# Attention heads stacked in two row groups, with three stacks in flight

## The chip, the cores and the metric

One core of a Trainium2 chip runs the whole program. The metric is the time of one execution in microseconds, as the device reports it; the time given is the median of three runs. The engines are TensorE (PE; its weight loads PEld), VectorE (DVE), ScalarE (ACT), GpSimd (POOL) and SyncE (SP), which here only issues transfers.

## The reference

A decoder of two layers works on 16 sequences of 128 tokens, 128 wide, in float32. Layer 0 is self-attention with 16 heads of 8 and a relative position bias, then a one-head cross-attention with a tanh gate, then a mixture of 16 experts applied four times. Layer 1 is causal self-attention, masked cross-attention (both 16 heads of 8) and a feed-forward block with ternary weights and a short convolution. After each block stand a residual and a layer norm. The change touches the three attentions with 16 heads:

```python
q, k, v = split_heads(x @ Wq + bq), split_heads(x @ Wk + bk), split_heads(x @ Wv + bv)
energy  = einsum('bhqd,bhkd->bhqk', q, k) + bias          # bias: layer 0; causal or given mask: layer 1
att     = softmax(energy * scale, axis=-1)                # scale: 1/(sqrt(C) temp), or head_dim**-0.5
out     = einsum('bhqk,bhkd->bhqd', att, v) -> (B, N, C) @ Wp
```

## The kernel before, in words

Every engine runs its own program, written out by hand and tied to the others by semaphores. The stages follow one another: constants and bias tables; attention of layer 0; cross-attention; the experts (eight sections of half the tokens); the two attentions of layer 1 as one run; the feed-forward block.

**Chunks and steps.** An attention takes four chunks of four sequences; layer 0 has four chunks (n = 0 to 3), layer 1 eight (n = 4 to 11). A step t handles one sequence, in a software pipeline: scores of sequence t, transposed scores and Exp of t - 1, attention times V of t - 2, division of t - 3, output projection, residual and norm statistics of t - 4. The order of the work on each engine is the order of its program, so an instruction that waits holds up all behind it.

**Terms and stacks.** q and k are computed for a chunk at once (`build_*`, one PSUM bank, `pb(6)`, for all builds in turn). For accuracy each is split into three bf16 terms: ScalarE writes the first (L375), DVE subtracts it from the float32 result (L398), POOL makes the second and third (L409, L411). SP stores the terms to DRAM (L312) and reads them back rearranged (L322, twelve transfers of eight partitions each): `stack` holds per head 48 rows, 6 pairs of terms times 8 dimensions, and 80 rows of zeros, so that one matmul with 128 rows gives the sum of six products. Two stacks are in flight. `WHEN` places the builds for chunk n + 1 in the steps of chunk n: q in its first step, k in its second, v in its third.

**A step on TensorE.** `scores` writes 8 heads per half into two PSUM banks: per bank a mask or bias matmul of 512 columns (L437, in layer 0 two of L433), then four heads of 128 columns (L441). DVE takes the negated maximum of each head (L615). The 16 maxima per query are split into two bf16 parts, `nparts`, turned by TensorE (L520), copied (L657) and multiplied with a 0/1 pattern `m_rows` into `mexp`, 128 x 2048 (L661), so that a matmul with ones (L454) subtracts them in the transposed scores (`scores_t`: L454, four heads L458, mask L468 or three bias matmuls L463). Exp (L546) reads those, and attention times V (L531) uses float32 in column groups of 32.

**Starts.** `big` is both the stacks and the weights of the experts, so its unused rows are zeroed before either attention run: by POOL and ScalarE at the start, by ScalarE and DVE after the experts (`zeroed_0`, `zeroed_1`). After the first stack SP loads `x_all` and 22 late weights.

## Time and profile before

| | |
|---|---|
| median of 3 runs | 1279.18 us (1278.93 to 1288.25) |
| profiled execution | 1280.36 us, its span 1278.6 us |
| TensorE busy | 904.3 us, 71% |
| VectorE busy | 652.3 us, 51% |
| ScalarE busy | 539.0 us, 42% |
| GpSimd busy | 203.2 us, 16% |
| mean granted TensorE clock | 0.876 |

Busy shares are means over stages with different limits, so a stage is read from its own stretch: layer 0's attention runs from 58 to 257 us, the experts from 340 to 767, layer 1's attentions from 803 to about 1158, the feed-forward block to the end. In the timeline an engine's idle time before an instruction and what ended it stand in brackets.

### The profile page before, as it was taken

The numbers are of one execution on the slowest core, as the hardware profiler recorded it, in microseconds if no ns is written. First come the engines' busy times: TensorE is split into PE (matmuls) and PEld (weight loads), VectorE is DVE, ScalarE is ACT, GpSimd is POOL, SyncE is SP. The second block draws the span as 40 slices with busy tenths as digits, with TensorE's granted clock in tenths as the row PEclk, the third lists the DMA queues.
The fourth block names the chain that finished last, engine by engine and source line by source line (L and its number), as shares of the span: only waits on it lengthen the run. The fifth ranks groups of instructions, "written<-read, shape, count | busy, mean of one in ns | idle before, by whom it ended". The sixth has DMA issues, their size and how long they took to land.

```text
span 1278.6 us, 23636 instructions
## 1 busy us (share of the span) xinstructions
PE 904.3 (71%) x8077; PEld 718.3 (56%) x8138; DVE 652.3 (51%) x1784; ACT 539.0 (42%) x967; POOL 203.2 (16%) x228
## 2 busy tenths in 40 slices
PE   3187898675299998999898991666776587673443
PEld 1045565433299988899898990444554464451222
DVE  5064576645532313323133251665865677676887
ACT  3122232231166766666576662222322233244642
POOL 8011010000204222242222403110110011000000
PEclk9998898987599999999999995878988998895555
DMA  4852350048113222232222316324423532300000
GB/s 132 125 81 49 48 79 14 1 129 262 42 58 90 72 83 73 75 95 66 81 75 74 102 57 119 53 39 63 70 53 45 82 59 61 41 2 1 0 17 17
DMA packets 106115, 85.71 MB, mean 67 GB/s; under 512 B 10512, under 2 KB 96272, under 8 KB 106000
## 3 DMA queue, kind: packets, MB, share of 16 engines
q1 hardware_dynamic: 101584, 74.71, 27.4%
q0 software_dynamic: 4416, 9.45, 2.6%
q8 instruction: 75, 1.23, 0.4%
q14 instruction: 40, 0.33, 0.1%
HBM read 53.28 MB, written 29.80 MB: 65 GB/s over the span
## 4 chain that ended last, share of the span: by engine, by line
PE 33%; DMA 26%; DVE 14%; POOL 10%; issue 7%; ACT 5%; SPq 5%; ACTq 0%; POOLq 0%; DVEq 0%
DMA big<-parts_k 18%; PE bank L1320 7%; PE bank L1330 7%; SPq L322 5%; POOL slots_x L1144 3%; POOL scratch_b L1152 3%; DMA parts_k<-qkp 3%; DVE x_all L597 2%; PE bank L463 2%; PE bank L458 2%; DMA rest<-slots_x 2%; PE bank L441 2%; PE bank L433 1%; DMA scratch_b<-slots_y,small 1%; PE bank L454 1%
## 5 line engine op out<-in xcount | busy, mean ns | idle before, releaser
L546 ACT ACTIVATE scratch_e<-bank,score_scale 128x1024 f32<-128x1024 f32 x96 | 106.9, 1113 | 318.7 <-PE bank L468 201.2
L615 DVE TENSOR_REDUCE nmax<-bank 128x8 f32<-128x1024 f32 x96 | 117.4, 1223 | 183.7 <-PE bank L441 182.9
L1330 PE MATMUL bank<-big,qkp 128*128 x1472 | 197.8, 278 | 6.7 <-ACT qkp L1352 5.9
L1320 PE MATMUL bank<-qkp 128*128 128x128 f32 x1472 | 198.6, 279 | 5.3 <-ACT qkp L1346 3.4
L1320 PEld LDWEIGHTS bank<-qkp 128*128 128x128 f32 x1472 | 181.7, 194 | 9.2 <-ACT qkp L1346 5.0
L1330 PEld LDWEIGHTS bank<-big,qkp 128*128 128x128 f32 x1472 | 179.8, 193 | 9.7 <-issue 9.5
L1369 DVE COPY qkp<-bank 128x128 f32<-128x128 f32 x184 | 53.4, 290 | 230.5 <-PE bank L1311 200.0
L1346 ACT COPY qkp<-big 128x512 f32 x184 | 113.7, 618 | 81.3 <-issue 63.7
L1352 ACT ACTIVATE qkp<-bank 128x512 f32<-128x512 f32 x184 | 109.0, 592 | 40.4 <-PE bank L1320 31.2
L1144 POOL DMA_INDIRECT slots_x<-scratch_b,small x64 | 62.1, 970 | 205.4 <-DVE small L1272 188.4
L458 PE MATMUL bank<-big 128*128 128x128 bf16 x768 | 79.1, 229 | 8.9 <-DVE mx L661 6.1
L458 PEld LDWEIGHTS bank<-big 128*128 128x128 bf16 x768 | 63.2, 103 | 39.0 <-issue 8.8
L441 PEld LDWEIGHTS bank<-big 128*128 128x128 bf16 x768 | 64.5, 105 | 36.6 <-issue 10.4
L433 PE MATMUL bank<-scratch_b,anti_b 128*128 128x512 bf16 x117 | 39.4, 414 | 60.1 <-DMA big<-parts_k 57.4
L441 PE MATMUL bank<-big 128*128 128x128 bf16 x768 | 81.3, 233 | 0.0
L1152 POOL DMA_INDIRECT scratch_b<-slots_y,small x64 | 60.9, 952 | 111.8 <-DMA slots_y<-scratch_b 56.8
L409 POOL CAST qkp<-rest 128x512 bf16<-128x512 f32 x24 | 14.9, 623 | 394.8 <-DVE rest L398 394.8
L437 PE MATMUL bank<-causal_b,ident_b 128*128 128x512 bf16 x64 | 27.3, 427 | 65.1 <-DMA big<-parts_k 53.4
L1311 PE MATMUL bank<-ident,rest 128*128 128x128 f32 x184 | 51.5, 281 | 28.2 <-DMA rest<-slots_x 27.8
L454 PE MATMUL bank<-mx,ones_b 128*128 128x512 bf16 x154 | 61.3, 398 | 6.7 <-ACT scratch_e L546 4.2
L661 DVE TENSOR_TENSOR mx<-mt_sb,m_rows 128x2048 bf16<-128x2048 bf16 x48 | 58.8, 1225 | 1.6
L437 PE MATMUL bank<-scratch_b,ident_b 128*128 128x512 bf16 x64 | 26.5, 414 | 43.5 <-DMA big<-parts_k 34.5
(254 smaller groups left out, 1473.9 us busy)
## 6 DMA issues: line engine op xcount, KB each, us to landing
rest<-slots_x SPq DMA_DIRECT2D x40, 256.0 KB
big<-parts_q SPq DMA_DIRECT2D x72, 128.0 KB
big<-parts_k SPq DMA_DIRECT2D x72, 128.0 KB
slots_y<-scratch_b SPq DMA_DIRECT2D x20, 256.0 KB
slots_y<-chunks SPq DMA_DIRECT2D x20, 256.0 KB
parts_q<-qkp SPq DMA_DIRECT2D x12, 384.0 KB, 2.5
parts_k<-qkp SPq DMA_DIRECT2D x12, 384.0 KB, 3.5
big<-in_L_ffn_W SPq DMA_DIRECT2D x1, 4096.0 KB, 20.7
```

Of the source, the lines that this page charges most:

```text
L322: sp.dma_start(stack[HD * r:HD * r + HD, p, w, :, :], parts_dram[p][w].ap()[part].rearrange("(h d) t -> d h t", h=H)).then_inc(stacked[p], 16)
L441: mm = pe.matmul(dst[:, P * k:P * k + P], stack[:, p, 0, h, P * j:P * j + P], stack[:, p, 1, h, P * j:P * j + P], start=False, stop=(k == ...
L454: pe.matmul(heads(dst), ones_b[:, :], mexp[:, m0:m0 + 4, :], start=True, stop=False, skip_group_check=True)
L458: pe.matmul(dst[:, P * k:P * k + P], stack[:, p, 1, h, P * j:P * j + P], stack[:, p, 0, h, P * j:P * j + P], start=False, stop=False, skip ...
L546: act.activation(probs[g % 2][:, 1024 * half:1024 * half + 1024], bank[1][:, :], ACT.Exp, scale=score_scale[:, s:s + 1]).then_inc(exp_done, 1)
L615: dve.tensor_reduce(nmax[:, 8 * half:8 * half + 8], heads(bank[0][:, :]), AX.X, ALU.max, negate=True).then_inc(s_free, 1)
L1144: pool.indirect_dma_start(out=slots_x[s % 2], out_offset=bass.IndirectOffsetOnAxis(ap=posi[s % 2][:, t:t + 1], axis=0), in_=tok_x[:, t, :] ...
L1152: pool.indirect_dma_start(out=tok_y[h][:, t, :], out_offset=None, in_=slots_y[h], in_offset=bass.IndirectOffsetOnAxis(ap=posi[h][:, t:t + ...
L1320: mm = pe.matmul(pb(2 + j % 2)[:, P * c:P * c + P], w1_block[j % 2][:, P * c:P * c + P], xsT_sb[j % 2], start=True, stop=True, skip_group_ ...
L1330: mm = pe.matmul(pb(6 + j % 2)[:, 0:D], hT_sb[j % 2][:, P * c:P * c + P], w2_sb[:, bass.ds(e + P * c, D)], start=(c == 0), stop=(c == FC - 1))
L1346: act.copy(w1_block[j % 2], w1_sb[:, bass.ds(e, FF)]).then_inc(w1_copied, 1)
L1352: act.activation(hT_sb[j % 2], pb(2 + j % 2), ACT.Silu).then_inc(h_made, 1)
```

## The change

- **Row groups.** Eight heads lie in rows 0 to 47 of a stack and the other eight in rows 64 to 111. A score matmul reads 48 rows, and matmuls of the two groups alternate, each group writing its own PSUM bank. No row need be zero, so the zeroing is gone.
- **Three stacks** (`NBUF`), and the builds of a chunk are placed by `build_step` five to six steps before its first use; the first two chunks of a run are built ahead of it, v two steps before use.
- **Transfers.** The columns of Wq and Wk are reordered by `by_depth`, so that for one dimension the heads lie side by side in DRAM. The k terms are stored with their copies (six sets of rows instead of three), and eight transfers with runs of 8 KB (three for q and one for k in each row group) fill a stack. SP issues the first two stacks back to back, then `x_all` and the late loads; the load of a chunk's input comes after the stack of the chunk before.
- **Residuals.** ScalarE reads the PSUM bank twice and frees it; POOL does the first subtraction too. POOL adds the row bias of a chunk after the terms of the next.
- **Maxima.** `nparts` is spread so that its transpose has four blocks of rows, two for each row group; `mexp` is 128 x 512, read straight from PSUM, and a pattern in `half_rows` picks the half. In `scores_t` the mask or bias matmuls come first, ahead of the wait for `mexp`.
- **Small things.** The q and k bias of layer 0 is turned by a matmul; POOL reorders the weights of layer 1 ahead of its table work for the experts; `attn_pool` does two chunks of terms before the last gather of the experts.

The lines of `restack`, `scores` and `scores_t` that go are those printed above; here stand the ones that come.

```diff
-Q_TERMS = (0, 0, 0, 1, 1, 2)
-K_TERMS = (0, 1, 2, 0, 1, 0)
+Q_RUNS = ((0, 3), (3, 2), (5, 1))
+K_PARTS = ((0, 0, 3), (1, 3, 2), (2, 5, 1))
+HH = H // 2
+ROWS = 6 * HD
+NBUF = 3
...
-        parts_dram = [[nc.dram_tensor(f"parts_{w}{p}", [3, D, CT], BF16) for w in "qk"] for p in range(2)]
+        q_dram = [nc.dram_tensor(f"parts_q{p}", [3, D, CT], BF16) for p in range(2)]
+        k_dram = [nc.dram_tensor(f"parts_k{p}", [6, D, CT], BF16) for p in range(2)]
...
-        stack = big[:, :].bitcast(BF16).rearrange("p (c w h t) -> p c w h t", c=2, w=2, h=H)
+        stack = big[:, 0:4096 * NBUF].bitcast(BF16).rearrange("p (c w h t) -> p c w h t", c=NBUF, w=2, h=HH)
...
-        mexp = mx[:, :].bitcast(BF16).rearrange("p (h q) -> p h q", h=H)
+        mexp = mx[:, 0:256].bitcast(BF16).rearrange("p (k q) -> p k q", k=4)
...
+        def by_depth(w):
+
+            return w.rearrange("p n (h d) -> p n d h", h=H)
...
-        WHEN = {"x": (0, 0), "q": (0, 1), "k": (1, 0), "v": (2, 0)}
         NORMED = (0, 2 * NCH, 3 * NCH)
+        def build_step(first, n, what):
+
+            i = n - first
+            at = max(CB * i - 6, CB) if n == NCH + 2 else CB * i - 6
+            return {"x": (at, 0), "q": (at, 1), "k": (at + 1, 0), "v": (CB * i - 2, 0)}[what]
...
             def restack(n):
+                p, b = n % 2, n % NBUF
                 if n >= 2:
+                    sp.wait_ge(stacked[(n - 2) % NBUF], 128 * ((n - 2) // NBUF + 1))
+                sp.wait_ge(parts_made[p], 2 * (n // 2) + 1)
+                sp.dma_start(q_dram[p].ap().rearrange("n d t -> d n t"), qkp[:, p, 0, :, :]).then_inc(
+                    parts_stored[p][0], 16)
+                sp.wait_ge(parts_made[p], 2 * (n // 2) + 2)
+                for part, r, copies in K_PARTS:
+                    sp.dma_start(k_dram[p].ap()[r:r + copies].rearrange("n d t -> d n t"),
+                                 over(qkp[:, p, 1, part, :], copies)).then_inc(parts_stored[p][1], 16)
+                if n >= NBUF:
+
+                    sp.wait_ge(st_ready, 2 * CB * (n - NBUF + 1))
+                if n == NCH:
+                    sp.wait_ge(w1_copied, NB * SECTIONS)
+                if n == NCH + 1:
+                    sp.wait_ge(y_ready, NB * SECTIONS)
+                sp.wait_ge(parts_stored[p][0], 16 * (n // 2) + 16)
+                for hh in range(2):
+                    for r, terms in Q_RUNS:
+                        at = 64 * hh + HD * r
+                        sp.dma_start(stack[at:at + HD * terms, b, 0, :, :].rearrange("r h t -> r (h t)"),
+                                     bass.AP(q_dram[p], hh * HH * CT, [[H * CT, HD * terms], [1, HH * CT]])).then_inc(
+                                         stacked[b], 16)
+                sp.wait_ge(parts_stored[p][1], 48 * (n // 2) + 48)
+                for hh in range(2):
+                    sp.dma_start(stack[64 * hh:64 * hh + ROWS, b, 1, :, :].rearrange("r h t -> r (h t)"),
+                                 bass.AP(k_dram[p], hh * HH * CT, [[H * CT, ROWS], [1, HH * CT]])).then_inc(
+                                     stacked[b], 16)
...
             restack(first)
+            restack(first + 1)
             if not first:
-                sp.dma_start(xt[1], a["x_T"][:, CT:2 * CT]).then_inc(t_loaded[1], 16)
                 sp.dma_start(x_all[:, :, :], a["x"].rearrange("b t d -> t b d")).then_inc(x_loaded, 16)
                 late_loads(sp)
-            for n in range(first + 1, last):
+            for n in range(first + 2, last):
+                load(n)
                 restack(n)
-                load(n + 1)
...
-                act.activation(qkp[:, p, w, 0, :], pb(6), ACT.Identity, bias=abias[:, 2 * s + w:2 * s + w + 1]).then_inc(
-                    part1_made, 1)
+                act.activation(qkp[:, p, w, 0, :], pb(6), ACT.Identity, bias=abias[:, 2 * s + w:2 * s + w + 1])
+                act.activation(rest[p][w][:, :], pb(6), ACT.Identity, bias=abias[:, 2 * s + w:2 * s + w + 1]).then_inc(
+                    build_free, 1)
...
-            elif what != "x":
...
-                dve.scalar_tensor_tensor(rest[p][w][:, :], pb(6), abias[:, 2 * s + w:2 * s + w + 1],
-                                         qkp[:, p, w, 0, :], ALU.add, ALU.subtract).then_inc(build_free, 1)
...
+                    pool.tensor_tensor(rest[p][w][:, :], rest[p][w][:, :], qkp[:, p, w, 0, :],
+                                       ALU.subtract).then_inc(rest_made, 1)
+                    pool.wait_ge(rest_made, 2 * n + w + 1)
...
+                dst = [bank[0][:, 512 * b:512 * b + 512] for b in range(2)]
                 for b in range(2):
                     if s == 0:
                         for n in range(2):
+                            m0 = HH * b + 4 * half
+                            pe.matmul(heads(dst[b]), anti_b[:, :], bias_sb[:, 0, n, m0:m0 + 4, :], start=(n == 0),
                                       stop=False, skip_group_check=True)
                     else:
                         row = causal_b[:, :] if s == 1 else mask_neg[:, g % NSEQ, :]
+                        pe.matmul(heads(dst[b]), ident_b[:, :], over(row, 4), start=True, stop=False,
                                   skip_group_check=True)
+                for k in range(4):
+                    for b in range(2):
+                        r = slice(64 * b, 64 * b + ROWS)
+                        mm = pe.matmul(dst[b][:, P * k:P * k + P], stack[r, c, 0, 4 * half + k, P * j:P * j + P],
...
+                dst = [bank[1][:, 512 * b:512 * b + 512] for b in range(2)]
                 for b in range(2):
                     if s == 0:
                         for n in range(3):
+                            m0 = HH * b + 4 * half
+                            pe.matmul(heads(dst[b]), anti_b[:, :], bias_sb[:, 1, n, m0:m0 + 4, :], start=(n == 0),
+                                      stop=False, skip_group_check=True)
                     else:
                         row = causal_b[:, :] if s == 1 else mask_neg[:, g % NSEQ, :]
+                        pe.matmul(heads(dst[b]), row, over(ident_b[:, :], 4), start=True, stop=False,
+                                  skip_group_check=True)
+                pe.wait_ge(mexp_ready, g + 1)
+                for b in range(2):
+                    r = slice(64 * b, 64 * b + 64)
+                    pe.matmul(heads(dst[b]), half_rows[r, half, :], mexp[r, :, :], start=False, stop=False,
+                              skip_group_check=True)
+                for k in range(4):
+                    for b in range(2):
+                        r = slice(64 * b, 64 * b + ROWS)
+                        mm = pe.matmul(dst[b][:, P * k:P * k + P], stack[r, c, 1, 4 * half + k, P * j:P * j + P],
+                                       stack[r, c, 0, 4 * half + k, P * j:P * j + P], start=False, stop=(k == 3),
...
-                    link(dve.tensor_copy(nparts[:, 0:H], nmax[:, :]))
-                    dve.tensor_tensor(nparts[:, H:2 * H], nmax[:, :], nparts[:, 0:H], ALU.subtract).then_inc(
+                    link(dve.tensor_copy(spread[:, :, :, 0:4], blocked))
+                    dve.tensor_tensor(spread[:, :, :, 4:8], blocked, spread[:, :, :, 0:4], ALU.subtract).then_inc(
                         nm_ready, 1)
...
-                    dve.tensor_copy(mt_sb[:, :], pb(7).bitcast(BF16)[:, 0:P]).then_inc(mt_free, 1)
-                    dve.wait_ge(mt_free, t + 1)
                     if t:
                         dve.wait_ge(st_ready, 2 * t)
-                    dve.tensor_tensor(mexp, over(mt_sb[:, :], H), m_rows[:, :, :], ALU.mult).then_inc(mexp_ready, 1)
-                build_at(last, t, 1, lambda *b: build_dve(dve, *b))
+                    dve.tensor_tensor(mexp, over(pb(7).bitcast(BF16)[:, 0:P], 4), along(m_rows[:, :], P),
+                                      ALU.mult).then_inc(mexp_ready, 1)
...
+            for p in range(2):
+                sp.dma_start(xt[p], a["x_T"][:, CT * p:CT * p + CT]).then_inc(t_loaded[p], 16)
...
         def prep_act(act):
+            act.wait_ge(qk_bias_ready, 1)
+            act.copy(abias[:, 0:2], pb(1)[:, 0:2]).then_inc(qk_bias_made, 1)
+            act.wait_ge(qk_bias_made, 1)
             build_first(0, lambda *b: build_act(act, *b))
             act.wait_ge(const_made, CONSTS)
             for i in (1, 3):
                 act.wait_ge(bias_loaded[i], 16)
                 act.copy(*turned(i)).then_inc(bias_turned, 1)
-            act.copy(big[:, 8192:16384].rearrange("p (n d) -> p n d", d=D), over(zero_t[:, :], 64)).then_inc(
-                zeroed_1, 1)
...
-            step(pool.memset(m_rows[:, :, :], 0.0))
-            for n in range(2):
-                step(pool.affine_select(out=m_rows[:, :, :], in_=m_rows[:, :, :], compare_op=ALU.not_equal, fill=1.0,
-                                        base=-H * n, pattern=[[-1, H], [0, P]], channel_multiplier=1))
-            pool.memset(big[:, 0:8192], 0.0).then_inc(zeroed_0, 1)
...
-            attn_pool(pool, NCH, NCH + 1)
+            attn_pool(pool, NCH, NCH + 2)
...
-            act.wait_ge(w1_copied, NB * SECTIONS)
-            act.copy(big[:, 4096:8192].rearrange("p (n d) -> p n d", d=D), over(zero_t[:, :], 32)).then_inc(zeroed_0, 1)
-            act.wait_ge(y_ready, NB * SECTIONS)
-            act.copy(big[:, 12288:16384].rearrange("p (n d) -> p n d", d=D), over(zero_t[:, :], 32)).then_inc(
-                zeroed_1, 1)
...
-            dve.wait_ge(w1_copied, NB * SECTIONS)
-            dve.memset(big[:, 0:4096], 0.0).then_inc(zeroed_0, 1)
             build_first(NCH, lambda *b: build_dve(dve, *b))
-            dve.wait_ge(y_ready, NB * SECTIONS)
-            dve.memset(big[:, 8192:12288], 0.0).then_inc(zeroed_1, 1)

```

## Rows read from the trace of the kernel before

**Rows 1.** Waits of the whole run: engine, line, releaser: us in total, times, longest.

```profile
PE bank L437 <- DMA big<-parts_k: 87.9, 8, 28.5
...
PE bank L433 <- DMA big<-parts_k: 57.4, 4, 38.8
```

**Rows 2.** The chain that ended last, one chunk: start us, us, what.

```profile
862.41 3.52 DMA parts_k<-qkp
...
870.95 18.27 DMA big<-parts_k
```

**Rows 3.** Windows: stretch, length, busy us and instructions by engine, granted clock, DMA share, GB/s.

```profile
148.00:196.00 48.00, 40.60 (x389) 25.98 (x396) 31.23 (x71) 13.14 (x18) 4.80 (x5) 0.93 0.39 61
...
845.00:855.00 10.00, 9.26 (x89) 6.50 (x90) 4.69 (x10) 3.56 (x5) 0.00 (x0) 0.78 0.00 0
...
870.00:875.00 5.00, 4.12 (x60) 2.75 (x59) 4.83 (x10) 2.25 (x3) 0.00 (x0) 1.00 0.58 68
...
885.00:889.00 4.00, 0.00 (x0) 0.00 (x0) 0.00 (x0) 0.00 (x0) 0.00 (x0) 0.50 0.31 40
...
978.00:1024.00 46.00, 31.19 (x349) 22.11 (x353) 29.19 (x66) 13.62 (x19) 4.81 (x5) 0.87 0.39 58
```

**Rows 4.** Timeline, layer 1: start us, us, engine, line, operation [idle before, releaser].

```profile
802.91 0.61 PE L437 MATMUL bank<-causal_b,ident_b 128*128 128x512 bf16 x1 [28.48 <-DMA big<-parts_k]
...
868.61 1.23 DVE L615 TENSOR_REDUCE nmax<-bank 128x8 f32<-128x1024 f32 x1 [0.29 <-PE bank L441]
...
871.76 0.39 PE L437 MATMUL bank<-causal_b,ident_b 128*128 128x512 bf16 x1
...
977.89 0.61 PE L437 MATMUL bank<-scratch_b,ident_b 128*128 128x512 bf16 x1 [9.78 <-DMA big<-parts_k]
...
1005.53 0.39 PE L437 MATMUL bank<-scratch_b,ident_b 128*128 128x512 bf16 x1
...
1006.62 1.23 DVE L615 TENSOR_REDUCE nmax<-bank 128x8 f32<-128x1024 f32 x1
...
1007.29 0.38 PE L454 MATMUL bank<-mx,ones_b 128*128 128x512 bf16 x1
...
1007.50 0.39 PE L458 MATMUL bank<-big 128*128 128x128 bf16 x4
...
1011.64 1.08 PE L531 MATMUL bank<-scratch_e,vpad 128*32 128x128 f32 x32
...
1107.63 0.61 PE L437 MATMUL bank<-scratch_b,ident_b 128*128 128x512 bf16 x1 [7.32 <-DMA big<-parts_k]
```

**Rows 5.** Groups by line, 800 to 1108: count | busy us, mean ns of one | idle before.

```profile
L661 DVE TENSOR_TENSOR mx<-mt_sb,m_rows 128x2048 bf16<-128x2048 bf16 x28 | 34.3, 1225 | 1.0
...
L411 POOL TENSOR_TENSOR qkp<-rest,qkp 128x512 bf16<-128x512 f32 x14 | 16.2, 1156 | 1.1
...
L398 DVE SCALAR_TENSOR_TENSOR rest<-bank,abias,qkp 128x512 f32<-128x512 f32 x14 | 10.4, 744 | 1.5 <-ACT qkp L375 1.5
...
L375 ACT ACTIVATE qkp<-bank,abias 128x512 bf16<-128x512 f32 x14 | 9.6, 683 | 5.8 <-PE bank L352 5.8
```

**Rows 6.** Timeline: the layer norm's four scalings, alone and beside POOL.

```profile
255.26 1.49 DVE L597 TENSOR_SCALAR x_all<-x_all,lnv 128x128 f32<-128x128 f32 x4
...
900.23 2.50 DVE L597 TENSOR_SCALAR x_all<-x_all,lnv 128x128 f32<-128x128 f32 x4
```

**Rows 7.** Windows, the bias rows' loads (columns as in rows 3).

```profile
20.00:26.00 6.00, 0.00 (x0) 0.00 (x0) 4.40 (x5) 3.49 (x1) 5.84 (x7) 1.00 0.84 260
```

**Rows 8.** Timeline of the start.

```profile
6.25 1.81 POOL L789 MEMSET m_rows<- 128x2048 bf16 x1
...
12.44 6.92 POOL L793 MEMSET big<- 128x8192 f32 x1
...
22.51 7.66 ACT L753 COPY scratch_b<-scratch_e 128x2048 bf16<-128x2048 bf16 x2 [6.11 <-POOL zero_t L799]
...
58.11 1.01 PE L433 MATMUL bank<-scratch_b,anti_b 128*128 128x512 bf16 x2 [38.80 <-DMA big<-parts_k]
```

More of the change, by code:

```diff
@@ L154, in decoder @@
         parts_stored = [sem2(f"parts_stored{p}_") for p in range(2)]
-        stacked = sem2("stacked")
+        stacked = [sem(f"stacked{b}") for b in range(NBUF)]
         bias_added = sem("bias_added")
@@ L293, in build_first @@
                 build(n, what)
+            for what in BUILD[n // NCH][:-1]:
+                build(n + 1, what)
         def attn_sp(sp, first, last):
@@ L351, in build_pe @@
                     pe.wait_ge(t_loaded[p], 16 * (c // 2) + 16)
-                mm = pe.matmul(pb(6), wq, xt[p], start=True, stop=True)
+                mm = pe.matmul(pb(6), w_depth[:, 2 * s, :], xt[p], start=True, stop=True)
             elif what == "k":
@@ L355, in build_pe @@
                     pe.wait_ge(t_loaded[p], 16 * (NIT + c // 2) + 16)
-                mm = pe.matmul(pb(6), wk, ct[p] if s == 2 else xt[p], start=True, stop=True)
+                mm = pe.matmul(pb(6), w_depth[:, 2 * s + 1, :], ct[p] if s == 2 else xt[p], start=True, stop=True)
             else:
@@ L412, in attn_pool @@
                                        ALU.subtract).then_inc(parts_made[p], 1)
[L413 to L417 removed]
+                for m in [n - 1] * (n > first) + [n] * (n == last - 1):
+                    s, c = m // NCH, m % NCH
+                    if s != 1:
+                        if m == 0:
+                            pool.wait_ge(x_loaded, 16)
+                        pool.tensor_tensor(xc[c], xc[c], over(row_bias[:, s, :], CB), ALU.add).then_inc(bias_added, 1)
         def attn_pe(pe, first, last, beside=lambda step: None):
@@ L446, in scores_t @@
             def scores_t(g, half):
-                s, p, j = g // NSEQ, g // CB % 2, g % CB
+                s, c, j = g // NSEQ, g // CB % NBUF, g % CB
                 if g + half:
                     pe.wait_ge(exp_done, 2 * g + half)
+                dst = [bank[1][:, 512 * b:512 * b + 512] for b in range(2)]
                 for b in range(2):
-                    dst = bank[1][:, 512 * b:512 * b + 512]
-                    m0 = 8 * half + 4 * b
-                    pe.matmul(heads(dst), ones_b[:, :], mexp[:, m0:m0 + 4, :], start=True, stop=False,
-                              skip_group_check=True)
-                    for k in range(4):
-                        h = m0 + k
-                        pe.matmul(dst[:, P * k:P * k + P], stack[:, p, 1, h, P * j:P * j + P],
-                                  stack[:, p, 0, h, P * j:P * j + P], start=False, stop=False,
-                                  skip_group_check=True)
@@ L465, in scores_t @@
                     else:
                         row = causal_b[:, :] if s == 1 else mask_neg[:, g % NSEQ, :]
-                        mm = pe.matmul(heads(dst), row, over(ident_b[:, :], 4), start=False, stop=True,
+                        pe.matmul(heads(dst[b]), row, over(ident_b[:, :], 4), start=True, stop=False,
[5 more added lines that the diff above has]
+                              skip_group_check=True)
@@ L812, in prep_pe @@
             pe.wait_ge(front_loaded, 16 * FRONT)
+            pe.wait_ge(const_made, 8)
+            pe.wait_ge(w_depth_made, 2)
+            for n in range(2):
+                mm = pe.matmul(pb(1)[:, n:n + 1], bias_depth[0:1, n, :], ones[0:1, 0:1], start=True, stop=True,
+                               skip_group_check=True)
+            mm.then_inc(qk_bias_ready, 1)
             build_first(0, lambda *b: build_pe(pe, *b))
```

129 lines of the change are left out of this document (64 added, 65 removed).

## The prediction

> **What bounds the kernel now.** I read the waits first. TensorE stood 87.9 us before L437 (eight chunks of layer 1) and 57.4 us before L433 (four chunks of layer 0) for one transfer, the stacked terms `big<-parts_k`. The longest of each, 28.5 and 38.8 us, are the two cold starts, which leaves 59.4 us over seven chunk boundaries and 18.6 us over three: 8.5 and 6.2 us each [rows 1]. The chain that ended last shows why: the terms of chunk n+1 are made one or two steps into chunk n, then come 3.5 us of storing and, from 866 to 889, the twelve narrow reads, the last piece alone 18.3 us [rows 2]. The windows add two things. During the reads the sixteen DMA engines are 0.58 busy at 68 GB/s. And at the end of the wait TensorE's granted clock is 0.50 (1.2 GHz); in the ten microseconds after one it averages 0.78, so 22% of ten, 2.2 us, are lost again [rows 3]. So some 10 us of every chunk (43.5 us: 802.91 to 1107.63 over seven [rows 4]) are a cold wait.
>
> Then the step of one sequence inside a chunk, from the timeline. The step without builds runs from 1005.53 to the end of its L531 at about 1012.65: 7.1 us [rows 4]. Two loops run through it. One is mexp, half the transposed scores, Exp, the other half, the transposes, mexp again; it makes the 7.1. The other is scores, maximum, scores, maximum, nparts and its turn, attention times V, scores again: 1.1 us from the first mask matmul to the maximum (1005.53 to 1006.62) and 1.23 for the maximum, both twice, and 1.9 from the end of the second maximum to the next step (868.61 + 1.23 to 871.76), together 6.6 us [rows 4].
>
> **The change, part by part.**
>
> *mexp.* DVE's 128x2048 product (1.225 us) becomes 128x512 read from PSUM; the nearest row is the 128x512 subtraction from PSUM, 0.744 [rows 5]. The copy to `mt_sb` goes too: 0.7 in all. Two of the four wide matmuls of each transposed half move ahead of the mexp wait or are halved (0.21 each, 1007.29 to 1007.50 [rows 4]). The first loop falls to 7.1 - 0.7 - 0.85 - 0.65 (next paragraph), about 5 us, and no longer binds.
>
> *Row groups.* Per half, eight score matmuls of 128 columns alternate between two groups of rows. No row shows row groups. Bounds: no overlap keeps them at 53 ns each (a quarter of the 0.21); the nearest row for overlap is L531, whose 32 matmuls into column groups pass in 1.08 us, 34 ns each [rows 4]. I take 34: 0.27 for eight instead of 0.43, and for the rows of maxima two wide ones in 0.27 instead of 0.43. Against this stand eight changes of array shape per step, without a row: between nothing and the part of a matmul's duration that its successor hides, 0.38 - 0.21 = 0.17 us [rows 4]. I take 0.1. TensorE gets 2 x 0.16 + 2 x 0.32 = 1.0 us back per step and pays 0.8; the second loop gains 2 x (0.16 - 0.1). A plain step goes from 7.1 to 6.4 us (6.1 with free changes, 7.1 without overlap).
>
> The Trainium skill, "TensorEngine Tiling (Array Packing)", section Key Properties, speaks against the change: "Changing tiling mode (not just tile) drains the TensorE"; its section Theoretical Speedup allows up to 2x for a contraction of 64 or less. By the drain without overlap the sum is that of rival 1, by the full factor without a drain that of rival 2.
>
> *Residuals.* The DVE subtraction (0.744, twice a chunk) goes; ScalarE does a second pass of 0.683, twice, and POOL a third of 1.156 per set of terms [rows 5]. ScalarE has only its Exps on a loop, so the 1.4 us a chunk lie under TensorE's steps; without that cover they cost 1.4. POOL's pass makes the terms 1.2 us later, under five steps of slack. But POOL can hold DVE up: four scalings of L597 took 2.50 us beside POOL's passes and 1.49 alone [rows 6]. Two more passes a chunk cost 0 to 2.3 us; I take 0, since the builds move away from the scalings.
>
> "SBUF — State Buffer" of the Trainium skill, section "SBUF: two separate sides", says that of DVE and GpSimd whichever starts first holds their shared port for the whole instruction and the other fully blocks. By it every added pass can stop a DVE copy or scaling: rival 3.
>
> *Transfers.* Stores grow by 384 KB of copied k terms; twelve reads become eight with 8 KB runs, 1.57 MB as before. With the 4 KB runs of the bias rows the core moved 260 GB/s [rows 7]; so reads of 5 to 7 us and stores of 6: some 11 us from terms to stack where the chain shows 27 [rows 2]. In the steady state none of it shows: terms are built five to six steps, some 32 us, before use, into the third buffer. Even 68 GB/s again (23 us of reads) would fit. What is moved on SP's queue: a context load now follows the reads of the chunk before and has two to three steps, 18 us, left. In layer 0 `x_all` and 22 late loads stand ahead of the `x_T` load for chunk 2, which TensorE needs at step 2 and behind which its whole queue would stand. I price that at 2 us (0 to 12).
>
> *A chunk of layer 1.* Four steps of 6.4 are 25.6. What lay under the wait comes into the open: `ln_begin` ends 1.65 after the next maximum could start, newton costs 0.95, the scalings 1.15. Builds: v, the wait for DVE to empty the one bank, then x and q, 3.1 beyond the small slack; k 0.8. Together 33.2. The other way round, the chunk at 977.89 held 34.8 us of work [rows 4]; less 2.0 for the clock, 4 x 0.7 for the steps, 1.3 for the subtraction and the slow scalings, plus 2.65 for `ln_begin` and the bank: 31.4. I take 32.5. Its floor is the engines' own work, about 29 (31.2 on TensorE and 29.2 on DVE now [rows 3], less the above), its top 35.5. Seven chunks: 7 x (43.5 - 32.5) = 77, less 6 for the second half's combine and layer norm, which DVE does in the first steps and which the waits hid: **71 us**.
>
> *Layer 0.* Two and three bias matmuls per half make its steps TensorE's: 40.6 of 48 us [rows 3]. A chunk loses the wait (6.2), the cold clock (2.2) and 0.2 a step: 39. Two chunks give 18, the first 5.5 (its wait less the stall above), the last 3: **26.5**.
>
> *First start.* POOL spends 6.25 to 19.36 on `m_rows` and `big`, ahead of the first terms [rows 8]. Without them the chain is the builds of two chunks through one bank: five fills from about 12 us (an estimate: loads, two reorderings, the bias turn), each q and k some 1.2 on TensorE, 1.4 on ScalarE and a handover, v 3: to 29. The stack is in by 33. But ScalarE does all this ahead of its two bias turns (7.66 [rows 8]): 36.7, so first scores at 37.5 instead of 58.1: **20.5** (14 to 24).
>
> *Second start.* Zeroing no longer gates it; 27 us from terms to stack become 11, plus 1.2 for POOL's pass and 1 for the mask load beside it: 789 instead of 802.9, **14** (10 to 17). POOL's last gather moves some 10 us back, behind two sets of terms; DVE wants it at step 1, so it costs 0 to 5, and I take 0.
>
> *Last chunk:* no cold start, four shorter steps: **4.5**.
>
> Sum: 71 + 26.5 + 20.5 + 14 + 4.5 = 136.5. The profiled execution took 1280.4 (span 1278.6); that gives 1143.9, and as it stood 1.2 above the median, **1143**.
>
> **Rivals.**
> 1. *Row groups don't overlap and the changes of shape cost.* Steps 0.7 longer in both layers, 32 + 16 of them: **1177**. For it: no row shows row groups at work. Against: L531.
> 2. *They overlap freely.* Steps 6.1 in layer 1 and 8.0 in layer 0: 10 + 15 less, **1118**.
> 3. *POOL holds DVE up* by 2.3 us in eleven chunks: 25 more, **1168**. For it: the 2.50 of [rows 6]. Against: most of DVE's step reads PSUM.
> 4. *Stacks are still waited for,* SP's order or the third pass making them late: 5 us at eleven boundaries, **1198**. Or the wide reads run no better than the narrow: only the starts lose, 25 us.
> 5. *Slower: the clock.* If paired matmuls leave the array so idle that the granted clock stays at 1.2 GHz through the steps, TensorE's 5.5 us of a step become 11 and layer 0's 7.4 become 15. Chunks then take about 50 and 65 us, and with both starts still gained the kernel some **1370**. It decides from about six tenths of the steps (137 gained against 226 lost if all run so). Against: from 870 to 875 the clock is 1.00 with TensorE idle a sixth of the time [rows 3].
>
> **How the numbers follow.** Forecast 0.50, then 0.16, 0.14, 0.07, 0.08 and 0.05. The range 1105 to 1190 takes in the chunk's bounds and leaves out the clock and most of rival 4. A change of 1% is about what a measurement here can tell from none: faster by more 0.94, within 0.02, slower 0.04.
>
> **What would show it.** In the trace after: L437 and L433 no longer released by `big`; chunks of layer 1 32 to 33 us apart; first scores near 37, released by ScalarE's bias turn; eight score matmuls in 0.27; mexp 0.7; granted clock near 1.00 across boundaries. I am wrong if eight matmuls still take 0.43, if DVE's scalings stretch beside POOL, or if a stack is waited for.

## The result, and the profile after

The changed kernel takes 1145.41 us (median of 4 runs, 1143.71 to 1150.38) beside 1283.72 for the kernel before on the same chip: ratio 0.8945, 95% interval 0.8911 to 0.8978. The forecast was 1143, range 1105 to 1190. The profiled execution has a span of 1143.7 us against 1278.6, so 134.9 us are to be found.

Both traces are cut at the same events: the first scores, the last four scalings of an attention's layer norm, the first matmul of layer 1's builds, the eighth chunk's start. The two cuts of before that are not in the rows above, from its timelines (the second view ends after two of the four scalings):

```profile
765.52 0.66 PE L347 MATMUL bank<-ident,x_all 128*128 128x128 f32 x4 [0.36 <-ACT chunks L1358]
...
1166.46 0.73 DVE L597 TENSOR_SCALAR x_all<-x_all,lnv 128x128 f32<-128x128 f32 x2
```

The timeline of after, with the same cuts and with the rows that answer to [rows 4] and [rows 8] (start us, us, engine, line, operation, then in brackets the idle time before it and its releaser):

```profile
28.44 7.64 ACT L807 COPY scratch_b<-scratch_e 128x2048 bf16<-128x2048 bf16 x2
...
37.02 1.86 PE L476 MATMUL bank<-scratch_b,anti_b 128*128 128x512 bf16 x4 [9.77 <-DMA big<-parts_k]
...
206.92 1.49 DVE L645 TENSOR_SCALAR x_all<-x_all,lnv 128x128 f32<-128x128 f32 x4
...
717.24 0.66 PE L392 MATMUL bank<-ident,x_all 128*128 128x128 f32 x4 [0.36 <-ACT chunks L1424]
...
742.79 1.03 PE L480 MATMUL bank<-causal_b,ident_b 128*128 128x512 bf16 x2 [8.93 <-DMA big<-parts_k]
...
811.97 0.60 PE L480 MATMUL bank<-causal_b,ident_b 128*128 128x512 bf16 x2
...
976.65 0.61 PE L480 MATMUL bank<-scratch_b,ident_b 128*128 128x512 bf16 x2
...
1031.29 1.49 DVE L645 TENSOR_SCALAR x_all<-x_all,lnv 128x128 f32<-128x128 f32 x4
```

| stretch | before | after | gain | forecast |
|---|---|---|---|---|
| to the first scores | 58.11 | 37.02 | 21.1 | 20.5 |
| layer 0, first scores to last scalings (255.26 before, [rows 6]) | 197.2 | 169.9 | 27.3 | 26.5 |
| from there to layer 1's first build | 510.3 | 510.3 | 0 | 0 |
| first build to first scores of layer 1 | 37.4 | 25.6 | 11.8 | 14 |
| seven chunks of layer 1 | 304.7 | 233.9 | 70.8 | 71 |
| last chunk and the end of the attention | 58.8 | 54.6 | 4.2 | 4.5 |
| the feed-forward block | 112.1 | 112.4 | -0.3 | 0 |

The waits of TensorE in after (engine, line, releaser: us in total, times, longest) answer to [rows 1]: of 145.3 us in twelve waits for a stack only the two starts are left, 18.7 us.

```profile
PE bank L476 <- DMA big<-parts_k: 9.8, 1, 9.8
PE bank L480 <- DMA big<-parts_k: 8.9, 1, 8.9
...
PE bank L397 <- DMA chunks<-in_x_T: 2.7, 1, 2.7
```

At the chunk boundaries, where [rows 3] had 0.50 and 0.78, TensorE's granted clock is now 1.00 at five of the seven in layer 1, 0.95 at the first (774 to 780) and 0.81 at the last (973 to 981); no stack is waited for at any. The window around the second (busy us and instructions of PE, PEld, DVE, ACT, POOL; granted clock; DMA share; GB/s):

```profile
809.00:814.00 5.00, 4.62 (x73) 2.74 (x72) 4.52 (x18) 1.84 (x3) 2.97 (x3) 1.00 0.43 144
```

And one step inside a chunk, the scaling of the last chunk's layer norm at its head:

```profile
819.73 0.68 DVE L710 TENSOR_TENSOR mx<-bank,m_rows 128x512 bf16<-128x512 bf16 x1
...
820.17 0.60 PE L480 MATMUL bank<-causal_b,ident_b 128*128 128x512 bf16 x2
...
820.33 1.49 DVE L645 TENSOR_SCALAR x_all<-x_all,lnv 128x128 f32<-128x128 f32 x4
...
821.73 1.22 DVE L666 TENSOR_REDUCE nmax<-bank 128x8 f32<-128x1024 f32 x1
...
828.11 1.23 DVE L666 TENSOR_REDUCE nmax<-bank 128x8 f32<-128x1024 f32 x1 [0.74 <-PE bank L485]
```

mexp takes 0.68. From one first maximum to the next are 6.38 us, with nothing of a build in between: the plain step. (From mask to mask the same step has 6.96, since the scalings hold its own first maximum back.) The five chunks from 811.97 to 976.65 take 32.9 on average: 31.8 the first two, 33.2 to 34.3 the others.

### The profile page after: what moved, and what is told of

Same layout as the page of the kernel before. It is cut to its first block, busy times and chain, and to the rows that moved or that the text cites. A ratio compares the mean times of both kernels' runs of the same rounds, so it can differ in the third digit from the quotient of the medians.

```text
span 1143.7 us, 23567 instructions
## 1 busy us (share of the span) xinstructions
PE 888.5 (78%) x8120; PEld 647.9 (57%) x8142; DVE 585.3 (51%) x1718; ACT 540.5 (47%) x989; POOL 216.7 (19%) x250
## 4 chain that ended last, share of the span: by engine, by line
PE 41%; DVE 22%; issue 11%; POOL 10%; DMA 8%; ACT 5%; SPq 3%; ACTq 0%; DVEq 0%; POOLq 0%
PE bank L1386 5%; PE bank L1396 5%; POOL slots_x L1206 4%; POOL scratch_b L1214 4%; DVE nmax L666 3%; PE bank L500 3%; PE bank L579 3%; DMA rest<-slots_x 2%; PE bank L480 2%; DVE x_all L645 2%; PE bank L485 2%; PE bank L505 2%; PE bank L510 2%; PE bank L476 2%; SPq L779 2%
## 5 line engine op out<-in xcount | busy, mean ns | idle before, releaser
L1412 ACT COPY qkp<-big 128x512 f32 x184 | 113.7, 618 | 82.5 <-issue 54.6
L1214 POOL DMA_INDIRECT scratch_b<-slots_y,small x64 | 60.9, 952 | 112.1 <-DMA slots_y<-scratch_b 57.6
L445 POOL TENSOR_TENSOR rest<-rest,qkp 128x512 f32<-128x512 f32 x24 | 28.6, 1193 | 250.5 <-ACT rest L421 250.5
L579 PE MATMUL bank<-scratch_e,vpad 128*32 128x128 f32 x1536 | 52.3, 277 | 0.0
L615 ACT COPY osb<-bank 128x512 f32<-128x512 f32 x48 | 28.1, 585 | 48.5 <-PE bank L579 48.4
L500 PE MATMUL bank<-scratch_b,anti_b 128*128 128x512 bf16 x188 | 47.7, 389 | 1.4 <-ACT scratch_e L594 0.9
L485 PEld LDWEIGHTS bank<-big 48*128 48x128 bf16 x768 | 22.9, 98 | 44.4 <-issue 44.4
L476 PE MATMUL bank<-scratch_b,anti_b 128*128 128x512 bf16 x113 | 32.2, 403 | 15.6 <-DMA big<-parts_k 9.8
L579 PEld LDWEIGHTS bank<-scratch_e,vpad 128*32 128x32 f32 x1536 | 39.4, 110 | 8.5 <-issue 3.0
L1377 PEld LDWEIGHTS bank<-ident,rest 128*128 128x128 f32 x184 | 27.7, 151 | 28.7 <-issue 28.7
L485 PE MATMUL bank<-big 48*128 48x128 bf16 x768 | 40.4, 228 | 0.0
L515 PE MATMUL bank<-big 48*128 48x128 bf16 x768 | 39.7, 225 | 0.0
```

What stands on the lines that cost most here:

```text
L485: mm = pe.matmul(dst[b][:, P * k:P * k + P], stack[r, c, 0, 4 * half + k, P * j:P * j + P], stack[r, c, 1, 4 * half + k, P * j:P * j + P], ...
L500: pe.matmul(heads(dst[b]), anti_b[:, :], bias_sb[:, 1, n, m0:m0 + 4, :], start=(n == 0), stop=False, skip_group_check=True)
L579: mm = pe.matmul(pb(4)[r:r + 32, P * q:P * q + P], vpad[:, p, j, h, :], probs[g % 2][:, P * n:P * n + P], start=True, stop=True, skip_grou ...
L1214: pool.indirect_dma_start(out=tok_y[h][:, t, :], out_offset=None, in_=slots_y[h], in_offset=bass.IndirectOffsetOnAxis(ap=posi[h][:, t:t + ...
L1377: pe.transpose(pb(j % 2)[:, 0:P], xs_sb[j // GRP % 2][:, D * (j % GRP):D * (j % GRP) + D], ident[:, :]).then_inc(xsT_ready, 1)
L1412: act.copy(w1_block[j % 2], w1_sb[:, bass.ds(e, FF)]).then_inc(w1_copied, 1)
```

## The experiments

All start from the changed kernel. Ratios are to the kernel before, measured beside each run; the changed kernel's is 0.8945.

**1. No alternation of the row groups.** My theory: neighbours in different row groups overlap. Rival 1: they don't.

```diff
-                for k in range(4):
-                    for b in range(2):
+                for b in range(2):
+                    for k in range(4):
```

This in `scores`; in `scores_t` each bank's matmul with `half_rows` comes just ahead of its four heads.

> The same matmuls as the changed kernel, but each bank's rows of maxima and four heads are issued together, so that neighbours lie in the same row group. If pairs of neighbours in different row groups overlap (forecast: 34 ns each instead of 53), eight heads go from 0.32 to about 0.53, four times a step, and the two rows of maxima from 0.23 to up to 0.43: 10 to 16 us in layer 0, whose steps are TensorE's, and 10 to 30 in layer 1: about 1175 us (1160 to 1190). If they don't overlap (rival 1), nothing changes: 1145.

1165.57 us, 0.9110 (0.9067 to 0.9152). One half of a step in layer 0, first after, then this kernel:

```profile
137.42 1.03 PE L476 MATMUL bank<-scratch_b,anti_b 128*128 128x512 bf16 x4
138.38 0.40 PE L485 MATMUL bank<-big 48*128 48x128 bf16 x8
138.71 1.47 PE L500 MATMUL bank<-scratch_b,anti_b 128*128 128x512 bf16 x5
140.11 0.39 PE L510 MATMUL bank<-mx,half_rows 64*128 64x512 bf16 x2
140.34 0.39 PE L515 MATMUL bank<-big 48*128 48x128 bf16 x8
140.65 0.49 PE L549 MATMUL bank<-w,oh 128*128 128x128 f32 x2
```

```profile
133.06 0.41 PE L485 MATMUL bank<-big 48*128 48x128 bf16 x8
133.40 1.47 PE L500 MATMUL bank<-scratch_b,anti_b 128*128 128x512 bf16 x6
134.80 0.39 PE L510 MATMUL bank<-mx,half_rows 64*128 64x512 bf16 x1
...
135.03 0.39 PE L510 MATMUL bank<-mx,half_rows 64*128 64x512 bf16 x1
...
135.57 0.49 PE L548 MATMUL bank<-w,oh 128*128 128x128 f32 x2
```

Read from start to start: rows of maxima and heads of a transposed half take 0.54 in after (140.11 to 140.65) and 0.77 here: the first row of maxima has its 0.23 to itself. But the eight heads of the scores take 0.33 and 0.34: their order does nothing. So the 20 us come from the maxima's rows alone (0.23, twice a step, 48 steps: 22; the traces have 8.6 longer in layer 0's attention and 12.3 in layer 1's), and the row for the heads left both theories open.

**2. One row group only.** To tell whether 48-row matmuls overlap at a distance or are short by themselves.

```diff
-                        r = slice(64 * b, 64 * b + ROWS)
+                        r = slice(64 * b, 64 * b + ROWS) if s == 0 else slice(0, ROWS)
```

This in `scores` only; the transposed scores are as they were.

> The changed kernel with all sixteen score matmuls of a step in layer 1 reading row group 0 (eight heads are scored twice and the other eight left out of the maxima; the transposed scores are as they were). Issuing them group by group left eight at 0.33 us. If it is overlap between row groups all the same, seen over four matmuls, eight now take 0.53 and the loop through the maxima grows by 0.4 us a step: 1158 us. If 34 ns is what one matmul of 48 rows and 128 columns takes by itself, nothing changes: 1145.

1155.27 us, 0.9036 (0.8966 to 0.9106). From the first head to the next mask:

```profile
836.09 0.62 PE L485 MATMUL bank<-big 48*128 48x128 bf16 x8
836.64 0.60 PE L505 MATMUL bank<-ident_b,causal_b 128*128 128x512 bf16 x2
```

0.55; in after it is 0.32 in layer 1 (868.70 to 869.02). The overlap is between row groups, and it reaches over at least the four matmuls of a group.

**3. Fewer changes of shape.** In layer 0 both sets of bias matmuls come first, then the heads of the scores, the maxima's rows and the transposed heads.

```diff
-                    scores(t, 0)
+                    scores(t, 0, (0,))
...
-                    scores_t(t - 1, 0)
+                    scores_t(t - 1, 0, (0,))
+                    if first == 0 and t < g1:
+                        scores(t, 0, (1,))
+                    scores_t(t - 1, 0, (1,))
```

Part 0 is the bias matmuls, part 1 the rest; half 1 likewise, in layer 0 only.

> The changed kernel with the bias matmuls of the scores and of the transposed scores issued together in layer 0, then the matmuls of 48 and 64 rows of both: four changes of array shape a step less, the same matmuls. Layer 0's steps are TensorE's. If a change costs 0.1 us (forecast), 0.4 us a step over 15 steps: 1139 us. If changes are free, 1145 or a little above, since the first maximum comes 1.3 us later.

1158.36 us, 0.9054 (0.8987 to 0.9120): slower than both forecasts.

```profile
135.14 1.04 PE L476 MATMUL bank<-scratch_b,anti_b 128*128 128x512 bf16 x4 [0.62 <-DVE nmax L680]
136.01 1.46 PE L502 MATMUL bank<-scratch_b,anti_b 128*128 128x512 bf16 x6
137.40 0.40 PE L487 MATMUL bank<-big 48*128 48x128 bf16 x8
137.63 0.38 PE L514 MATMUL bank<-mx,half_rows 64*128 64x512 bf16 x2
137.85 0.39 PE L519 MATMUL bank<-big 48*128 48x128 bf16 x8
138.17 0.49 PE L563 MATMUL bank<-w,oh 128*128 128x128 f32 x2
```

The same matmuls take 3.03 here (135.14 to 138.17) and 3.23 in after (137.42 to 140.65): two changes less save 0.20, 0.1 each, as forecast. With no change behind them the eight heads of the scores take 0.23 (137.40 to 137.63). But TensorE now waits for VectorE, since the transposed bias (136.01 to 137.40) stands ahead of the scores: from 60 to 200 us it waits 6.6 us for maxima (2.1 in after) and 8.9 ahead of the turn of `nparts`. The steps go from 8.8 to 9.9: the loop through the maxima stood just under TensorE's own work.

**4 to 6. Early builds and wide transfers, apart.** The first edit puts the builds where the kernel before had them (late); the third kernel has both edits. Theory of the prediction: a stack is ready because it is begun five steps ahead; the speed of its transfers shows at the starts alone. Rival: the wide transfers did it.

```diff
-            at = max(CB * i - 6, CB) if n == NCH + 2 else CB * i - 6
+            at = CB * i - 4
```

The second edit makes the reads narrow, for q here and for k likewise:

```diff
-                        at = 64 * hh + HD * r
-                        sp.dma_start(stack[at:at + HD * terms, b, 0, :, :].rearrange("r h t -> r (h t)"),
+                        for i in range(terms):
+                            at = 64 * hh + HD * (r + i)
+                            sp.dma_start(stack[at:at + HD, b, 0, :, :].rearrange("r h t -> r (h t)"),
...
```

> The changed kernel with the builds of a chunk two steps later, where the kernel before had them: q in the first step of the chunk before, k in its second; transfers stay wide. Terms come some 16 us into a chunk of 33, stores and wide reads take 11 to 15. If the width of the transfers is what took the boundary waits away, no wait or at most 2 us a boundary comes back, and the 2.7 us for the layer 0 input goes: 1140 to 1160 us, I take 1145. If the early builds and the third stack did it, the waits of 6 to 8.5 us come back at the boundaries, with the cold clock: 1200 to 1230.

> The changed kernel with every read of a stack cut into pieces of eight partitions (24 instead of 8 transfers a stack, same bytes), builds early as they are. If the early builds cover the transfer (forecast), no boundary waits; only the two starts lose some 12 us each: 1169 us. If the width of the transfers did it, boundary waits of 3 to 8 us come back at nine boundaries as well: 1195 to 1240.

> Both: builds two steps later and narrow reads, with the third stack kept. Either theory of the two single edits expects the old boundary waits here, 8 to 14 us at ten boundaries with the cold clock, plus the two starts: 1230 to 1300 us. If this too shows no boundary waits, neither width nor early builds was their cause.

| | wide | narrow |
|---|---|---|
| early | 1145.41 (0.8945) | 1172.91 (0.9175; 0.9129 to 0.9222) |
| late | 1133.46 (0.8872; 0.8826 to 0.8919) | 1206.80 (0.9436; 0.9363 to 0.9509) |

Their waits for stacks, late, early with narrow reads, late with narrow reads:

```profile
PE bank L476 <- DMA big<-parts_k: 10.0, 1, 10.0
PE bank L480 <- DMA big<-parts_k: 9.5, 2, 8.6
```

```profile
PE bank L483 <- DMA big<-parts_k: 22.9, 2, 14.7
PE bank L479 <- DMA big<-parts_k: 18.3, 1, 18.3
```

```profile
PE bank L483 <- DMA big<-parts_k: 71.5, 7, 16.7
...
PE bank L479 <- DMA big<-parts_k: 24.8, 3, 15.3
```

Early builds or wide transfers alone take the boundary waits away, all but one (8.2 us at one boundary early and narrow, 0.9 at one late and wide); without both they are back, eight of them, 64 us. So the theory holds as far as it goes, and so does its rival: each was enough. The third stack stayed in all four kernels, so what it is worth is not shown. The late kernel came out below its forecast of 1140 to 1160, and the one with both edits below the 1230 that both theories had as the least. The narrow reads cost at the starts: first scores at 45.48 (8.5 later), 6.7 more of waiting for the layer 0 input, 5.8 more at the second start, and that one boundary.

And the early builds cost: without them the kernel is some 10 us faster (the two intervals just touch, so the size is uncertain). In layer 0 the wait of 2.7 us for the input goes. In layer 1 seven chunks take 226.3 us instead of 234.1 (here and below from the first maximum to the eighth chunk's). Of these, 3.7 are the second chunk (35.6 to 31.8 from mask to mask), in which the early order placed the builds of two chunks. In the later chunks v of one chunk, and x and q of the next, had gone through one bank in one step (9.2 us from 827.13 to 836.35 in after), and v now stands alone there: 7.2 (849.45 to 856.62). Some of it is lost again: the scalings now meet GpSimd's passes, in a step of 9.3 us (from 840.12) that took 7.0.

**7, 8. GpSimd's passes.** Forecast: they cost VectorE nothing. Rival 3: 2.3 us a chunk. First more of them, then less:

```diff
+                    for i in range(2):
+                        pool.tensor_tensor(spare[:, i, :], rest[p][w][:, :], qkp[:, p, w, 1, :], ALU.subtract)
```

> The changed kernel with two more GpSimd passes of 1.16 us over every set of terms, into a spare tile that nothing reads (four more passes a chunk, twice what the change added). If GpSimd's passes cost VectorE nothing that shows (forecast), only the two starts grow, as their terms come 2.3 to 4.6 us later: 1146 to 1153 us. If GpSimd holds VectorE up as the slow scalings suggested (rival 3: 2.3 us for two passes), 4.6 us a chunk in eleven chunks: about 1195.

```diff
-                    pool.tensor_tensor(rest[p][w][:, :], rest[p][w][:, :], qkp[:, p, w, 0, :],
-                                       ALU.subtract).then_inc(rest_made, 1)
+                    if n < NCH:
+                        pool.tensor_tensor(rest[p][w][:, :], rest[p][w][:, :], qkp[:, p, w, 0, :],
+                                           ALU.subtract).then_inc(rest_made, 1)
...
```

> The changed kernel without GpSimd's subtraction of the first term in layer 1 (the second and third terms there are then not the residuals, and the scores differ): one of the two passes per set of terms that could stand in VectorE's way, two a chunk, is gone. If they cost nothing (forecast), the second start gains 1 to 2 us: 1144. If GpSimd holds VectorE up as the run with extra passes had it (2.65 us a chunk for four passes), two passes less give 1.3 us a chunk over seven chunks, and the start: 1134 us.

More: 1183.29 us, 0.9244 (0.9177 to 0.9311). 9.7 us are at the first start (first scores at 46.74); the seven chunks of layer 1 take 18.5 us longer, 2.65 each. Less: 1147.35 us, 0.8957 (0.8911 to 0.9002), no change: the seven chunks are 0.7 us longer, the second start waits 6.4 instead of 8.9, the layer 0 input 5.9 instead of 2.7. The rows show why, and it isn't that the passes are free. By line, 780 to 980 (count | busy us, mean ns | idle before), of after, of the kernel with more passes, of the late kernel:

```profile
L624 DVE TENSOR_SCALAR lnv<-lnv 128x4 f32<-128x4 f32 x6 | 3.9, 649 | 0.2
```

```profile
L627 DVE TENSOR_SCALAR lnv<-lnv 128x4 f32<-128x4 f32 (+1 forms) x6 | 5.6, 930 | 0.2
```

```profile
L624 DVE TENSOR_SCALAR lnv<-lnv 128x4 f32<-128x4 f32 x6 | 1.0, 170 | 0.2
```

A step of the layer norm that takes 0.17 us is held while a pass of GpSimd runs beside it. In after that pass is the row bias, which the change put behind the terms; in the kernel with less, the remaining passes (from 876.82 and from 877.93) meet VectorE's two steps on `nparts` instead:

```profile
875.74 1.28 POOL L460 TENSOR_TENSOR x_all<-x_all,row_bias 128x512 f32<-128x512 f32 x1
...
875.92 1.13 DVE L624 TENSOR_SCALAR lnv<-lnv 128x4 f32<-128x4 f32 x1
```

```profile
876.87 1.13 DVE L684 CAST nparts<-nmax 128x16 bf16<-128x16 f32 x1
878.04 1.19 DVE L685 TENSOR_TENSOR nparts<-nmax,nparts 128x16 bf16<-128x16 f32 x1
```

The hold is paid in the step. The first step of the three chunks in which L624 is held takes 9.7 to 10.9 us in after; it takes 8.2 in the two chunks before them, and 8.1 to 8.2 in the same three chunks of the late kernel, where L624 has its 0.17. With one pass less, these first steps take 7.5 to 7.7, but the steps just before them 9.9 to 10.0 instead of 7.4 to 7.5: the two together take 17.5 to 17.7, in after 17.2 to 18.3. So run 8 moved the hold and didn't take it away, and its unchanged time doesn't show that GpSimd's passes cost nothing. What the added subtraction costs by itself stays open.

**9. What releases the first scores.** One of ScalarE's two bias turns goes to VectorE, and the layer 0 input moves ahead of the late loads.

```diff
-            for i in (1, 3):
+            for i in (3,):
...
-            for i in (0, 2, 4):
+            for i in (0, 2, 1, 4):
...
+                load(2)
                 sp.dma_start(x_all[:, :, :], a["x"].rearrange("b t d -> t b d")).then_inc(x_loaded, 16)
```

> The changed kernel with one of ScalarE's two bias turns given to VectorE, and the layer 0 input of the third chunk loaded ahead of the full input and the late weights. If ScalarE's bias turn released the first scores (forecast), they start near 33 instead of 37.0; if the stack's transfer did, as the trace says, they stay at 37.0. The wait of 2.7 us for the input goes either way. 1139 us by the first, 1142.7 by the second.

1142.23 us, 0.8916 (0.8851 to 0.8982).

```profile
28.31 3.88 ACT L809 COPY scratch_b<-scratch_e 128x2048 bf16<-128x2048 bf16 x1
...
36.16 1.86 PE L478 MATMUL bank<-scratch_b,anti_b 128*128 128x512 bf16 x4 [9.04 <-DMA big<-parts_k]
```

The turns are done at 32.2, and the scores start at 36.16, not at 33: the stack's transfer released them. The wait for the input is gone.

**10, 11. Towards a better kernel.** The late builds, with the layer norm's small steps moved out of the way of the maxima and of GpSimd; and the same with the second stack's stores held back at the starts.

```diff
+        LN_PART = (((0, 5), (5, 5)), ((5, 5), (5, 5)), ((5, 10), (10, 13)), ((13, 19), (19, 19)))
...
-                if t >= g0 + 2 * CB and t % CB == 0:
+                if t >= g0 + 2 * CB and t % CB == CB - 1:
                     scale_chunk((t // CB - 2) % NCH)
```

`LN_PART` gives, for each of the four steps, which of the nineteen small steps lie between the two maxima and which at the end. The second kernel has this in `restack` as well:

```diff
+                if n == first + 1:
+                    sp.wait_ge(stacked[(n - 1) % NBUF], 128 * ((n - 1) // NBUF + 1))
```

> The kernel with the late builds, and VectorE's layer norm of a chunk cut up: its nineteen small steps lie between and behind the maxima of steps 0, 2 and 3 of the next chunk, away from GpSimd's passes, and its four scalings end step 3, where no pass of GpSimd runs, instead of step 0, where they took 3.41 us beside one. If VectorE's work ahead of the maxima and GpSimd's hold on it are what a chunk has left beyond four plain steps, a chunk of layer 1 falls from 31.2 to 29 or 30 us: 1122 us (1115 to 1128). If the builds on TensorE's bank are what is left, nothing moves: 1133.

> The kernel with the late builds and the spread layer norm, and the stores of the second chunk's terms held back at both starts until the first stack has landed. If those stores share the transfer engines with the first stack's reads and are why it took 11 us from its read to landing, the first scores of layer 1 come some 4 us earlier, those of layer 0 1 to 3: 1117 us. If the reads are as slow by themselves, the starts stay and nothing is gained: 1122, as without it.

1126.85 us, 0.8811 (0.8772 to 0.8851), and 1129.88, 0.8837 (0.8802 to 0.8872). The first beats the changed kernel by 1.5%, the intervals apart; over the late builds alone (0.8872) its gain is not clear of noise. Seven chunks of layer 1 take 224.0 us from mask to mask (233.9 in after), the quickest two 30.5 each, and five boundaries wait 0.6 to 3.2 us for stacks again, since four steps have become shorter than a late build with its transfers. The second gains nothing at the start of layer 1, where no store of the second chunk runs beside the first stack's reads now (timeline of SP's issues and TensorE's first scores):

```profile
725.29 2.47 SPq L365 DMA_DIRECT2D big<-parts_q  x6
727.81 0.77 SPq L370 DMA_DIRECT2D big<-parts_k  x2
...
739.45 1.03 PE L483 MATMUL bank<-causal_b,ident_b 128*128 128x512 bf16 x2 [8.72 <-DMA big<-parts_k]
```

From the last issue to the scores are 10.9 us (727.81 + 0.77 to 739.45): 1.57 MB in 14.2 us from the first issue, 111 GB/s. From 728.6 to 735.3, before GpSimd's gathers begin, the transfer engines are 0.95 busy at 130 GB/s, where [rows 7] had 0.84 at 260. At the start of layer 0, where SP issues nothing from 27.4 to 37.2, the first scores come at 37.35, no earlier than in after.

## Why the prediction was right, and where it wasn't

- **The bound.** Right: the boundary waits were cold waits, and without them a chunk is its steps and builds. Forecast 32.5 a chunk plus 6 once, 233.5 for seven; measured 233.9, the first two 33.6 and 35.6, then 32.9 on average. So the part that comes once is 3.4 and not 6, and the five others are 0.4 longer each: two errors that nearly cancel, which is luck. By run 4 most of the once-only part is the second chunk's doubled builds; the combine, to which I put it down, is not seen apart.
- **The plain step.** Forecast 6.4; 6.38 between first maxima. mexp: 0.744 as the nearest row, 0.68 measured.
- **Row groups.** Forecast 0.27 for eight matmuls by the row of L531, and 0.1 for each change of shape. Measured 0.33 with one change in it, and 0.23 with none (run 3); run 2 shows the overlap, run 1 that of the maxima's rows (0.23 for a pair), run 3 the 0.1. Rival 1 would have had 0.55. "TensorEngine Tiling (Array Packing)" of the Trainium skill says in Key Properties that different tiles "can execute LdWeights and Matmul in parallel", and run 2 agrees with that; the drain that the page names is at most the 0.1.
- **Residuals on GpSimd.** The term that was put at nothing with a reason too narrow. The scalings, from which the builds move away, do take 1.49 from the third chunk of layer 1 on (2.65 in the second), but GpSimd holds the layer norm's small steps and the casts as well. That costs 1.5 to 2.7 us in the first step of three chunks, and the cast of `nparts`, 0.46 instead of 0.17, lies on the way to the next step. It is part of the 32.9, so rival 3's mechanism is there, below its price of 2.3 in every chunk; that the sum came right is luck here too, since the two chunks without that hold took 31.8 and not 32.5. Run 8 doesn't show the passes to be free, and how much of the hold the added ones cause is open. "SBUF — State Buffer", section "SBUF: two separate sides", of the Trainium skill has the pair of ports as "an exclusive lock, not a bandwidth split"; the rows agree (0.17 us becomes 0.65 to 0.93 on average), while the maxima, which read PSUM, stay at 1.22 beside a pass.
- **Transfers.** The failed size: "reads of 5 to 7 us", from the 260 GB/s of [rows 7]. From the first issue to the scores they take 13.0 us at the start of layer 0 (24.06 to 37.02) and 13.9 at that of layer 1 (728.92 to 742.79). Before, 28.7 us passed from the last term to the scores of layer 1 (774.21 to 802.91); less the 16 of the sum, with 1 for the mask, 13.7 should have been left. It is 15.6 (727.22 to 742.79), which is nearly all of the 2.2 us missing there. Run 11 shows that the next stack's stores are not the cause. What limits the reads is left open: the loads of [rows 7] fill 128 partitions each and a stack's reads 8 to 48, and no run tells whether that is it.
- **First start.** Right in time, wrong in reason: I had the stack in by 33 and ScalarE's turn (to 36.08) as the releaser. By run 9 the stack itself lands just after the turn; its reads were the mis-sized ones. Two things end within a microsecond, so the error in the one didn't show in the sum.
- **Early builds.** "In the steady state none of it shows" was right, but five to six steps were more than the wide reads need. I priced the builds as exposed beyond their step (3.1) and didn't ask what placing them elsewhere would save: about 10 us of the whole (run 4).
- **Layer 0.** 27.3 against 26.5, with the input's stall at 2.7 against 2. In the other kernels with the early builds and this queue order the stall ran from 1.6 to 9.4 us, within the 0 to 12 of the forecast; with the builds late it is gone.

## What to carry to other kernels

When a transfer is waited for, more lead and a faster transfer are two separate cures; try each alone, for the second may be free where the first crowds other work. Small steps on VectorE can be moved into the gap that the loop leaves between two maxima, away from GpSimd's passes. When an edit changes nothing, see in the trace whether the cost is gone or has only moved: here the instruction held by GpSimd was another, and the time the same. A duration that agrees with the forecast doesn't prove the releaser: here two releasers lay within a microsecond, and only moving one told which it was.

## What the runs showed of the hardware

- Eight matmuls of 48 rows and 128 columns take 0.33 us in two row groups, whether the groups alternate or follow each other, and 0.55 in one, with one change of array shape in each figure.
- A change of array shape costs 0.1 us (two less save 0.20, run 3); with none, the eight matmuls in two row groups take 0.23.
- A step of VectorE of 0.17 us took 1.13 beside a pass of GpSimd of 1.28 (875.74 in after).
- VectorE's four scalings took 3.41 us beside passes of GpSimd, 1.49 alone; from the late kernel, with a maximum of the usual length beside the next passes:

```profile
840.27 3.41 DVE L645 TENSOR_SCALAR x_all<-x_all,lnv 128x128 f32<-128x128 f32 x4
840.53 1.16 POOL L445 TENSOR_TENSOR rest<-rest,qkp 128x512 f32<-128x512 f32 x1 [23.97 <-ACT rest L421]
...
845.85 1.22 DVE L666 TENSOR_REDUCE nmax<-bank 128x8 f32<-128x1024 f32 x1 [1.03 <-PE bank L485]
845.86 0.61 POOL L450 CAST qkp<-rest 128x512 bf16<-128x512 f32 x1
```
